# Sums of squares as two fp32r matmuls over a high and a low part, in place of one fp32 matmul

## The edit

`sq` is split on VectorE: `sq_hi` is its fp32r rounding, `sq_lo` the rest. Two fp32r matmuls add both into `tr`. The splits are placed as the first work of VectorE's step 2 (k) and step 7 (q), and the matmuls wait for them and no longer for ScalarE's square.

```diff
+        blocks_r = asb("blocks_r", [P, P], FP32R)
+        sq_hi, sq_lo = asb("sq_hi", [P, SEQ], FP32R), asb("sq_lo", [P, SEQ], FP32R)
...
             def sum_q(u):
                 begin("tr", TR_AT, ("sum_q", u), tr_free)
-                pe.wait_ge(sqq_done, u + 1)
-                nc.tensor.matmul(tr[:], blocks[:], sq[:], start=True, stop=True).then_inc(tr_ready, 1)
+                pe.wait_ge(sqq_split, u + 1)
+                nc.tensor.matmul(tr[:], blocks_r[:], sq_hi[:], start=True, stop=False, skip_group_check=True)
+                nc.tensor.matmul(tr[:], blocks_r[:], sq_lo[:], start=False, stop=True, skip_group_check=True)\
+                  .then_inc(tr_ready, 1)
...
+            def split_q(u):
+                dve.wait_ge(sqq_done, u + 1)
+                done(nc.vector.tensor_copy(sq_hi[:], sq[:]))
+                nc.vector.tensor_tensor(sq_lo[:], sq[:], sq_hi[:].bitcast(FP32), ALU.subtract)\
+                  .then_inc(sqq_split, 1)
...
                 elif s == 2:
                     if more and g == 2:
                         context_split(b + 1, 0)
+                    if nxt:
+                        split_k(u + 1)
                     if u:
                         finalize(u - 1, 1)
                     if nxt:
                         sums_k(u + 1)
...
                 else:
+                    if u + 2 < UNITS:
+                        split_q(u + 2)
                     if nxt:
                         stack_k(u + 1, 1)
...
+            done(nc.vector.tensor_copy(blocks_r[:], blocks[:]))
...
+            split_k(0)
             sums_k(0)
...
+            split_q(0)
             sums_q(0)
...
+            split_q(1)
             for u in range(UNITS):
```

More of the change, by code:

```diff
@@ L115, in moe_layer @@
         sqq_done, sqk_done = sem("sqq_done"), sem("sqk_done")
+        sqq_split, sqk_split = sem("sqq_split"), sem("sqk_split")
         ssq_ready, ssk_ready = sem("ssq_ready"), sem("ssk_ready")
@@ L329, in sum_q @@
                 begin("tr", TR_AT, ("sum_q", u), tr_free)
-                pe.wait_ge(sqq_done, u + 1)
-                nc.tensor.matmul(tr[:], blocks[:], sq[:], start=True, stop=True).then_inc(tr_ready, 1)
+                pe.wait_ge(sqq_split, u + 1)
+                nc.tensor.matmul(tr[:], blocks_r[:], sq_hi[:], start=True, stop=False, skip_group_check=True)
+                nc.tensor.matmul(tr[:], blocks_r[:], sq_lo[:], start=False, stop=True, skip_group_check=True)\
+                  .then_inc(tr_ready, 1)
             def sum_k(u):
                 begin("tr", TR_AT, ("sum_k", u), tr_free)
-                pe.wait_ge(sqk_done, u + 1)
-                nc.tensor.matmul(tr[:], blocks[:], sq[:], start=True, stop=True).then_inc(tr_ready, 1)
+                pe.wait_ge(sqk_split, u + 1)
+                nc.tensor.matmul(tr[:], blocks_r[:], sq_hi[:], start=True, stop=False, skip_group_check=True)
+                nc.tensor.matmul(tr[:], blocks_r[:], sq_lo[:], start=False, stop=True, skip_group_check=True)\
+                  .then_inc(tr_ready, 1)
             def out_transposes(u, ab):
@@ L738, in sums_q, with split_k @@
                 dve.sem_inc(ssq_ready)
+            def split_k(u):
+                dve.wait_ge(sqk_done, u + 1)
+                done(nc.vector.tensor_copy(sq_hi[:], sq[:]))
+                nc.vector.tensor_tensor(sq_lo[:], sq[:], sq_hi[:].bitcast(FP32), ALU.subtract)\
+                  .then_inc(sqk_split, 1)
             def sums_k(u):
```

## The computation

```python
def _rmsnorm(t):
    return t * jax.lax.rsqrt(jnp.mean(t * t, axis=-1, keepdims=True) + EPS)
...
q = _rmsnorm(q)
k = _rmsnorm(k)
scores = jnp.einsum('bhnd,bhmd->bhnm', q, k) * scale
attn = jax.nn.softmax(scores, axis=-1)
out = jnp.einsum('bhnm,bhmd->bhnd', attn, v)
```

## Where the time went without the edit

| | |
|---|---|
| time, median of 3 | 1066.86 us |
| profiled execution: its time, its span | 1065.45 us, 1063.7 us |
| attention loop, about | 50 to 525 us of the span |
| busy in 250 to 365 us (115 us) | PE 103.21, DVE 77.52, ACT 76.49 us |
| busy over the span | PE 968.7, DVE 701.5, ACT 515.9 us |
| one sum in fp32, two matmul instructions | 1.12 to 1.13 us |
| fp32r matmuls 128x512 one after another | 0.24 us from start to start, the last lasts 0.40 us |

### Profiler output for the unedited kernel

The page is one execution under the profiler, slowest core; times in us unless marked ns, Lnnn a source line. Parts: engine busy times, 40 slices in busy tenths (PEclk is TensorE's granted clock), DMA queues, the critical chain, the costliest instruction groups (busy, mean ns, idle before and its releaser), DMA issues.

```text
span 1063.7 us, 17881 instructions
## 1 busy us (share of the span) xinstructions
PE 968.7 (91%) x6728; PEld 694.7 (65%) x6729; DVE 701.5 (66%) x1383; ACT 515.9 (49%) x630; POOL 103.8 (10%) x135
## 2 busy tenths in 40 slices
PE   4788998889988899897599999999999999999996
PEld 3533543345434444342289898999899989999986
DVE  6676656677567666765467887547474765657598
ACT  4367676665776666777623324214142432333221
POOL 1000000000000000000100011101010101010274
PEclk9998999899999999999889999999999999999999
DMA  9300000001001010020141014523233335151286
GB/s 344 151 1 1 24 17 1 25 16 40 1 1 40 1 41 1 21 100 1 50 169 41 21 30 159 197 70 141 96 132 115 129 107 187 59 198 54 91 254 205
DMA packets 30024, 88.64 MB, mean 83 GB/s; under 512 B 5136, under 2 KB 5136, under 8 KB 25872
## 3 DMA queue, kind: packets, MB, share of 16 engines
q1 hardware_dynamic: 23088, 65.34, 16.6%
q0 software_dynamic: 6880, 22.55, 7.2%
HBM read 65.33 MB, written 22.54 MB: 83 GB/s over the span
## 4 chain that ended last, share of the span: by engine, by line
PE 42%; DVE 4%; DMA 2%; issue 1%; POOL 1%; ACT 0%; POOLq 0%; ACTq 0%; DVEq 0%; SPq 0%
PE z_ps L1164 13%; PE u_ps L1164 13%; PE y_ps L1164 13%; PE xt_ps L1177 2%; DMA xg<-xn_dram,index 2%; DVE x_sb L1597 1%; POOL w_raw L1123 1%; PE z_ps L1158 0%; DVE y_sb L1553 0%; PE xt_ps L1190 0%; DVE g_sb L1538 0%; DVE x_lo L1374 0%; DVE u_lo L1526 0%; DVE stats L1380 0%; DVE x_sb L1557 0%
## 5 line engine op out<-in xcount | busy, mean ns | idle before, releaser
L615 ACT ACTIVATE probs<-scores 128x2048 f32<-128x2048 f32 x128 | 240.2, 1877 | 80.6 <-PE scores L267 79.9
L1164 PE MATMUL u_ps<-x_hi,w_sb 128*128 128x256 f32 x896 | 164.9, 282 | 4.5 <-issue 2.3
L1164 PE MATMUL z_ps<-u_hi,w_sb 128*128 128x256 f32 x896 | 167.0, 284 | 1.2 <-DVE u_lo L1526 1.2
L1299 ACT ACTIVATE u_hi<-u_ps,b_ug 128x256 fp32r<-128x256 f32 x112 | 47.0, 470 | 237.3 <-PE u_ps L1164 237.3
L1164 PEld LDWEIGHTS u_ps<-x_hi,w_sb 128*128 128x128 f32 x896 | 139.9, 189 | 7.3 <-issue 3.6
L1164 PE MATMUL y_ps<-w_sb,g_hi 128*128 128x512 f32 x448 | 141.0, 395 | 0.6 <-DVE g_lo L1543 0.6
L1164 PEld LDWEIGHTS z_ps<-u_hi,w_sb 128*128 128x128 f32 x896 | 140.3, 189 | 1.6 <-DVE u_lo L1526 1.6
L283 PE MATMUL o_ps<-probs,v_sb 128*17 128x512 f32 x1024 | 137.8, 611 | 1.0 <-ACT probs L615 1.0
L1164 PE MATMUL z_ps<-u_lo,w_sb 128*128 128x256 f32 x448 | 126.1, 281 | 0.0
L1164 PE MATMUL u_ps<-x_lo,w_sb 128*128 128x256 f32 x448 | 125.7, 281 | 0.0
L267 PEld LDWEIGHTS scores<-q_st,k_hi 32*128 32x128 f32 x512 | 25.1, 184 | 142.0 <-ACT probs L615 89.8
(11 more groups left out here) (210 smaller groups left out, 1500.6 us busy)
## 6 DMA issues: line engine op xcount, KB each, us to landing
w_raw<-w_all SPq DMA_DIRECT2D x27, 1024.0 KB, 6.9
y_dram<-y_sb SPq DMA_DIRECT2D x40, 256.0 KB, 2.1
ctx_raw<-ctx_t SPq DMA_DIRECT2D x4, 1024.0 KB, 6.2
out<-x_sb SPq DMA_DIRECT2D x16, 256.0 KB, 3.6
y_dram<-xt SPq DMA_DIRECT2D x1, 3584.0 KB, 16.8
x_sb<-x SPq DMA_DIRECT2D x1, 3072.0 KB, 17.9
xn_dram<-xn SPq DMA_DIRECT2D x12, 256.0 KB, 2.0
bd<-b_down SPq DMA_DIRECT2D x9, 256.0 KB, 3.4
```

Source lines behind the costliest of these rows:

```text
L615: nc.scalar.activation(probs[:, t % 2], scores[:], ACT.Exp).then_inc(p_ready, 1)
L1164: ins = nc.tensor.matmul(out_ps, stat[a], mov[b], start=(first and a + b == 0), stop=(last and a == 1), skip_group_check=True)
L1299: last = nc.scalar.activation(u_hi[:, c, :], u_ps[:, b, a, :], ACT.Identity, bias=b_ug[:, par, 0, c:c + 1])
```

## A guess before measuring

Bound in turns: TensorE busiest, but VectorE holds the chain between units. 18 (q split) + 18 (k split) + 2 (start-up) - 4 (absorbed) = 34 us more, so 1101 us, 1084 to 1112 in 8 of 10 cases.

## Timing with the edit

Run time went up by 4.1%.

The changed kernel took 1110.07 us (median of 10 runs, 1106.11 to 1119.1) against 1066.89 us: 1.0414 times as long, 95% interval 1.0375 to 1.0452. The prediction was 1101 us, 1084 to 1112. The profiled execution has a span of 1104.1 us, 40.4 more than before.

What follows compares the result with a forecast made beforehand.

Steps and rivals of the forecast that it cites:

- The cheaper matmul: 32 sums on TensorE: two fp32r matmuls save 0.4 us each, 13 us, in steps where TensorE mostly has slack.
- The opposite case: k splits in VectorE's idle time, boundaries absorb q splits, TensorE's 13 us count: 1054 us; over 0.2% faster 3%.
- The q split at the boundary: Ahead of `stack_k` and `sums_q` on VectorE: some 14 boundaries each 1.2 to 1.3 us longer, 18 us.
- The k split: Ahead of `finalize`, which frees `tr`: next exp 1.6 us later in some 10 units, 0.4 us lost in others, 18 us.
- Start-up and absorption: Three splits and the copy of `blocks` cost some 2 us; 4 us taken off where other waits absorb a part.

## Review

### Why the prediction was right in its cause, and which terms were mis-sized

The prediction said slower, 1101 us within 1084 to 1112; measured were 1110 us. The main cause of the 43 us is the one it named: the cast and the subtraction, 1.1 us per sum on VectorE, stand in chains that the exp waits for. Most of it is at the boundary between two units (from the exp of step 7 to that of the next step 0), where 26.6 of the profile's 40.4 us were lost; 13.5 us were lost at the step from 2 to 3. With the cast and the subtraction of q alone on VectorE, over a constant tile that nobody waits for, and nothing else changed, the kernel took 1093.5 us against 1065.4; in its profile 6.6 us of the difference stood after the last exp, in code that the edit does not touch.

- **The cheaper matmul earns nothing.** Foretold: 0.4 us per sum, 13 us in all, mostly in slack. With the matmuls swapped and no split at all the kernel took 1068.5 us against 1066.7, ratio 1.0018 (0.9992 to 1.0043). Right: the sum became 0.4 us shorter, but that reached the next exp at only nine steps from 2 to 3 and three boundaries, under 5 us, which stretches at the lower clock elsewhere took back. The opposite case, in which TensorE's saving counts in full and gives 1054 us, is ruled out.
- **The q split at the boundary.** Foretold: 1.2 to 1.3 us at each of 14, 18 us, all of it VectorE's longer chain. Measured: 26.6 us. This is the term that was most mis-sized, and it missed in both directions. VectorE's chain costs less: with the same work on VectorE but no wait on TensorE, twelve of the fourteen boundaries cost 0.6 to 1.1 us, 0.95 on average, which makes 13 us for all. And the sum had no term for TensorE. Its queue stands at the sum until VectorE comes to the split, 1.5 to 4.6 us, with the next scores behind it, and at eight boundaries TensorE then worked in part at 1.2 GHz (mean granted clock 0.64 to 0.81 over these intervals). There the scores and not the logarithm ended last, and the boundaries cost 2.4 to 3.0 us each, 13 us more in all than 0.95 each. At three of the eight the scores had ended last before the change too, as the exp waited 0.55 us for them and the logarithm for nothing; the prediction charged VectorE's work there as everywhere.
- **A slow stretch, and not the length of the wait, tells a costly boundary from a cheap one.** At the same boundary, after the same wait of TensorE for the split (1.46 and 1.45 us), the changed kernel lost 0.96 us at a mean granted clock of 1.00, and the kernel with the q part alone 2.49 us at 0.72. With VectorE's q work alone three boundaries of one kind, each with a wait of TensorE of 2.6 us, cost 1.0, 2.4 and 2.5 us, and the last two had the lower clock. Not every slow stretch costs: the first boundary of the changed kernel had one (0.80) and lost 0.96 us.
- **The slow stretches can't simply be taken away.** Without TensorE's wait the kernel took 1.0249 times the time before (1.02 to 1.0298), with it 1.0269 (1.0229 to 1.031), which is the same within the noise: the boundaries cost 9.2 us less, but the other steps 6.2 us more. The mean granted clock over the attention loop was 0.97 before, 0.94 with the q part alone, and still 0.95 with VectorE's q work alone. With the q split one step earlier the kernel took 1102.5 us: the boundaries lost 7.5 us less, but the two intervals from step 1 to step 3 lost 4.0 us more, as TensorE stood idle for 6.0 us at another place and not for 4.3. Why the clock falls at one place and not at another stays open.
- **The k split.** Foretold: ready square waited for, `tr` freed late by `finalize`, 1.6 us in some 10 units and 0.4 in the others, 18 us. Measured: 1.1 to 1.3 us in eleven units, nothing in the others, 13.5 us, and 13.6 us when the k part was changed alone (there with one unit of 2.6 us and one of 0.7). The mechanism was right: TensorE waits 1.5 to 1.6 us for the release of `tr`, and saves 0.4. With the k split moved behind `finalize`, eight of the eleven lost 0.63 to 0.72 us and not 1.2. The size was not right, as the split took 1.2 us and not 1.3, and the release 0.7 us more and not 1.0; in the other units the new wait is 0 to 0.4 us, and neither it nor the saving of 0.4 us reaches the next exp.
- **Start-up and absorption.** Foretold: 2 us, and 4 us taken off. Measured in the profile: 2.6 us, and 1.7 us less in the other steps of the loop with 0.6 less after it. Too much was taken off: that step of the sum had no row behind it.

In sum: 18 + 18 + 2 - 4 = 34 us against 26.6 + 13.5 + 2.6 - 1.7 - 0.6 = 40.4 of the profile. That the total came so near is in part luck: for the two splits VectorE's delay was put at 36 us and is worth 13 + 13.5, and the 13 us of TensorE's late and slower work at eight boundaries, which the sum did not have, filled the gap.

The changed kernel's times spread from 1106.1 to 1119.1 us at mean granted clocks of 0.964 to 0.954, and the longer ones go with the lower clock. The 43 us of the medians thus hold some 3 us more than the profiled execution.

Two rules of the Trainium skill bear on this. Its page "TensorE: Matmul & The Clock Gate", in the section "HAM oscillation — how this bites in real kernels", describes a kernel in which TensorE's idle gaps throttle it again and again, so that the work after each gap runs cold. The trace agrees at one boundary: after 4.61 us of idle the matmuls took 0.63 us, and 0.40 us four microseconds after the wait had ended. The page "VectorE: DVE Perf Modes", section "The perf-mode tier table (the rule you actually need)", gives an fp32 copy in SBUF twice the rate of a two-operand fp32 operation. The trace has the same order with a smaller ratio: 0.42 us for the cast and 0.69 us for the subtraction, 1.6 times as long.

### What to carry to other kernels

A saving on the busiest engine is worth only what the next wait lets through: read for each place what ends last there, the busy engine's own work or another's chain. When a cheap operation gets a new producer on another engine, look up when that engine's queue reaches it, not only how long it works; every instruction behind the consumer waits too. And where a change makes TensorE wait in the middle of its work, read the granted clock stretch by stretch: here the lower clock made eight boundaries cost 2.4 to 3.0 us instead of about 1, and when the wait was moved or taken away, slow stretches turned up at other places.

### What the runs showed that was not expected

- The mixture of experts, untouched by every edit and with the attention long done, took 547.5 us after the last exp before, and 552.4, 552.6 and 554.1 us in the kernels with the k part alone, the q part alone and VectorE's q work alone. The mean granted clock over the first 160 us after the last exp was 0.95 before and 0.93, 0.91 and 0.91 in these three. In the last two, stretches of 10 us about 50 and 130 us after the last exp were granted 0.83 of the clock, where the kernel before had 1.00. Why it falls there in some kernels was not settled; it makes effects of under 5 us on this kernel hard to read from its time.
- TensorE's wait of 1.75 us ahead of the k sum was followed by six v projection matmuls at 0.62 to 0.63 us in the kernel with the k split behind `finalize`, a wait of 2.12 us at such a place in the same kernel by none, and a wait of 1.62 us in the changed kernel by none either: there the same matmuls took 0.39 to 0.40 us. The length of the last wait alone does not tell the clock.
- Less work on TensorE went with a lower clock: with the matmuls swapped and no split, the mean granted clock over the whole program was 0.961 to 0.970 in ten runs, against 0.967 to 0.978 in thirteen runs of the kernel before, and what the shorter sums had gained did not show in the time.
